# Moving one of GpSimd's two convolution chunks to VectorE in a two-layer convolution kernel

## The chip, the cores and the metric

The kernel runs on one core of a Trainium2 chip, as one launch. The metric is the time of the execution on the device in microseconds (us), the median of several executions. The core has five engines that run side by side and wait for each other by semaphores: TensorE (PE, with its weight loads PEld), VectorE (DVE), ScalarE (ACT), GpSimd (POOL) and SyncE (SP), which here only issues transfers. Each works through its own instructions strictly in the order in which they are written: a wait holds up all that stands behind it on that engine.

## The reference, cut to what matters

The input is 4 images of 384 channels and 128 x 128 pixels. Layer 0 normalises each image by groups of channels, then each pixel over its channels, and makes three tensors q, k and v from it: a 1x1 convolution (a 384 x 384 matrix per pixel) and, on its result, a depthwise 3x3 convolution. q and k give a channel attention per head, which is applied to v; a second layer norm and the input are added. Layer 1 is another normalisation and a depthwise 7x7 convolution. Only the q, k, v part of layer 0 is touched here:

```
x_norm = _layernorm_c(x, ln1_w, ln1_b)          # over the 384 channels of a pixel
q = _dwconv3x3(_conv1x1(x_norm, wq), dwq)
k = _dwconv3x3(_conv1x1(x_norm, wk), dwk)
v = _dwconv3x3(_conv1x1(x_norm, wv), dwv)
out = einsum(softmax(q_hat k_hat^T * scale), v) # q_hat, k_hat: rows of unit length over all pixels
```

## The kernel before

For each of the 4 images the kernel has two stages: first the q, k, v stage, in 16 blocks of 8 image rows (1024 pixels), then the attention stage. After the fourth image comes layer 1, in which GpSimd has no part but three fills at its start, while DVE uses the same kind of fused instruction there (L1519). The q, k, v stage is the one that the change touches.

The 1152 channels of q, k and v are nine **chunks** of 128: chunk m is q, k or v (m % 3) of channel group m // 3, so 2, 5 and 8 are v. `ORDER` is the order in which the chunks go through a block.

- **PE** makes the 1x1 convolution of each chunk as two tiles of 512 pixels, so 18 tiles t = 0..17 for a block, each three matmuls (L962) into one of two PSUM banks. Between them stand the sums for the next block's layer norm (`stats`, L944, 96 small matmuls after tile 10), the spreading of its inverse deviations (`spread`, L953, after tiles 13 and 15), and transposes (`turn`, L975) and products (L982) of the q and k of earlier blocks.
- **ACT** moves each tile to SBUF (`evict_u`, L718), after copying the two halo rows (L714). At tiles given by hand it also does other work: `CENTRE_AT` and `LATE_CENTRE_AT` say at which tile it starts a chunk's 3x3 convolution with the centre tap (`centre`, L729, into one of two PSUM accumulators, called slots); the last two chunks are started at tiles 0 and 2 of the following block. `make_y` (L682, six parts at tiles 4 to 9) prepares the next block's pixels; it signals `y_ready`, for which PE's `stats` wait, behind its sixth part. `evict_turned` (L755) and `square` (L741) serve the earlier block.
- **DVE** adds the other eight taps (`tap`, L1279), one fused multiply-add each. It interleaves the last four taps of one chunk with the first four of the next; a **phase** below is these eight taps. Two instructions of the next block's layer norm (`invert`, L1255 and L1258) stand in the phase numbered `INVERT_IN`. d counts the chunks that DVE convolves. The centre of chunk d waits until chunk d - 2 is done, since they share a slot.
- **POOL** convolves whole chunks by itself (`chunk`): the centre (L619), then for each of eight taps a product (L626) and a sum (L633). It also scales the next block's pixels by their inverse deviation (`normalise`, L606, two halves); tiles 0 and 1 of the next block wait for these.
- **SP** stores the v chunks to DRAM and loads the pixels of the block after next.

After the last block come the taps of the last image row (`tail`, L801 on ACT, L1319 on DVE), the last transposes, the softmax, and then the attention stage, whose first matmuls are L1088.

Of the kernel before, what the change touches and what calls it, by code (L numbers as in the profile page):

```python
# [26 lines left out]
NB = H // RB  # L27
PX = RB * W
TILE = 512
HALVES = PX // TILE  # L30
# [3 lines left out]
TAPS = [(dy, dx) for dy in range(3) for dx in range(3) if (dy, dx) != (1, 1)]  # L34
NT = len(TAPS)

ORDER = (5, 0, 1, 3, 8, 4, 6, 7, 2)
POOL_CHUNKS = (5, 8)
DVE_CHUNKS = tuple(m for m in ORDER if m not in POOL_CHUNKS)
ND = len(DVE_CHUNKS)  # L40
HALF_NT = NT // 2
POOL_OPS = 1 + 2 * NT
TURNS = RB * 6 // 4

CENTRE_AT = (5, 8, 10, 13, 15)
LATE_CENTRE_AT = (0, 2)
Y_AT = 4
STATS_AT = 10
INVERT_IN = 2
ROOT_AT = 12  # L50
SPREAD_AT = (13, 15)
TURN_AT = {7: 0, 8: 1, 9: 2, 11: 3, 12: 4, 14: 5, 16: 6, 17: 7}
# [30 lines left out]
def build(nc, x, w_qkv, dw_qkv, chans, w_avg, w_max, w_mix_ch, w_mix_ky,  # L83
# [3 lines left out]
    with ctx:  # L87
# [327 lines left out]
        def _(sp):  # L415
# [21 lines left out]
            def image(b, last_image):  # L437
# [7 lines left out]
                    sp.dma_start(dst.rearrange("p a n -> p (a n)"), accv[:, g, r0 * W:r1 * W]).then_inc(v_stored[g], 16)  # L445

                def first(n, i, odd, half, idx):
                    sp.wait_ge(pool_step, pool_count(n, 0))
                    sp.sem_inc(passed, 1)
                    store_v(n, i, idx, POOL_CHUNKS[0] // 3)  # L450
                    if i != 0:
                        sp.wait_ge(chunk_done, chunk_count(n - 1, ND - 1))
                        sp.sem_inc(passed, 1)
                        store_v(n - 1, 0 if i == 1 else None if i is None else i - 1, idx - 1, 0)
                    sp.wait_ge(pool_step, pool_count(n, 1))
                    sp.sem_inc(passed, 1)
                    store_v(n, i, idx, POOL_CHUNKS[1] // 3)
                    if i is None or i < NB - 2:

                        sp.wait_ge(u_ready, n * U_TILES + U_TILES)  # L460
                        sp.sem_inc(passed, 1)
                        cols = bass.ds(idx * PX + 2 * PX, PX) if i is None else slice((i + 2) * PX, (i + 3) * PX)
                        sp.dma_start(xin[:, odd], xb[:, :, cols]).then_inc(x_in[odd], 16)

                blocks(sp, b, 2, first)
                sp.wait_ge(chunk_done, chunk_count(b * NB + (NB - 1), ND - 1))
                sp.sem_inc(passed, 1)
                store_v(b * NB + (NB - 1), NB - 1, NB - 1, 0)
                sp.wait_ge(tail_tap, b * (5 * M9) + 5 * M9)
                sp.sem_inc(passed, 1)  # L470
                for g in range(G):
# [120 lines left out]
        def _(pool):  # L592
# [47 lines left out]
            def image(b, last_image):  # L640
                for j in range(HALVES):
                    normalise(b * NB, 0, j)

                def first(n, i, odd, half, idx):
                    chunk(n, i, 0)
                    chunk(n, i, 1, {} if i == NB - 1 else {4: lambda: normalise(n + 1, 1 - odd, 0),
                                                            6: lambda: normalise(n + 1, 1 - odd, 1)})

                blocks(pool, b, 2, first)

# [9 lines left out]
        def _(act):  # L660
# [61 lines left out]
            def centre(n, d, i, odd):  # L722

                m = DVE_CHUNKS[d]
                r0, r1 = rows_of(i)
                s = (odd + d) % 2
                act.wait_ge(chunk_done, chunk_count(n, d) - 2)
                act.wait_ge(u_evicted, n * U_TILES + (HALVES * (ORDER.index(m) + 1) + 2))
                A(ps[:, 2 * s:2 * s + 2, :].rearrange("p a (r w) -> p (a r) w", w=W)[:, r0:r1],  # L729
                  ubuf[:, m, r0 + 1:r1 + 1, 1:W + 1], ACT.Copy, scale=dw[:, m, 4:5]).then_inc(centre_ready, 1)  # L730
# [29 lines left out]
            def image(b, last_image):  # L760
# [35 lines left out]
                    evict_turned(n - 1, None, k)  # L796
                centre(n, ND - 1, None, 1)

                act.wait_ge(pool_step, pool_count(n, 1))
                for m in range(M9):  # L800
                    A(tail[:, m], ubuf[:, m, RB + 1, 1:W + 1], ACT.Copy, scale=dw[:, m, 4:5]).then_inc(tail_centre, 1)  # L801
                for k in range(TURNS):
# [391 lines left out]
        def _(dve):  # L1194
# [65 lines left out]
            def tap(n, i, odd, d, z, after):  # L1260

                m = DVE_CHUNKS[d]
                g, q = m // 3, m % 3
                r0, r1 = rows_of(i)
                s = (odd + d) % 2
                dy, dx = TAPS[z]
                acc = ps[:, 2 * s:2 * s + 2, :].rearrange("p a (r w) -> p (a r) w", w=W)[:, r0:r1]
                dst = (accv[:, g] if q == 2 else accs[:, odd, 2 * g + q])[:, r0 * W:r1 * W].rearrange("p (r w) -> p r w", w=W)
                last = z == NT - 1
                if z == 0:  # L1270
                    dve.wait_ge(centre_ready, n * ND + (d + 1))
                else:
                    dve.wait_ge(tap_done, after)
                if last and q == 2:
                    dve.wait_ge(v_stored[g], n * 16 + 16)
                if last and q != 2 and i not in (0, 1):
                    dve.wait_ge(turned, n * TURNS - TURNS)
                    dve.wait_ge(sq_done, n * (2 * G) + 2 - 2 * G)
                V.scalar_tensor_tensor(out=dst if last else acc, in0=ubuf[:, m, r0 + dy:r1 + dy, dx:dx + W],  # L1279
                                       scalar=dw[:, m, 3 * dy + dx:3 * dy + dx + 1], in1=acc,  # L1280
                                       op0=ALU.mult, op1=ALU.add).then_inc(chunk_done if last else tap_done, 1)

            def image(b, last_image):
# [4 lines left out]
                def first(n, i, odd, half, idx):  # L1288
# [3 lines left out]
                    for d in range(ND):  # L1292
                        cur_chunk = (n, i, odd, d)
                        for z in range(HALF_NT):
                            if prev is not None:
                                tap(*prev, HALF_NT + z, older)
                                if z < HALF_NT - 1:
                                    taken = taken + 1
                                    older = taken
                            if z == 2 and d == INVERT_IN and i != NB - 1:  # L1300
                                invert(n + 1)
                            tap(*cur_chunk, z, newer)
                            taken = taken + 1
# [310 lines left out]
```

## Time and profile before

| | |
|---|---|
| median of 3 runs | 10121.03 us (10119.7 to 10121.47) |
| the profiled execution | 10124.11 us |
| its span, first to last instruction | 10122.3 us |
| busy: PE, DVE, ACT, POOL | 7918.0, 7887.2, 4866.8, 6041.0 us |
| mean granted TensorE clock | 0.881 of full speed |

Busy shares here are means over three kinds of stage: POOL's 60% is nearly all in the four q, k, v stages. Rows of a timeline give the start, the length, the engine, the line, the operation, its operands and shapes, how many consecutive ones the row merges, and in brackets the idle time just before with what ended it.

### The profile page before, as it was taken

The numbers are of one execution on the slowest core, as the hardware profiler recorded it, in microseconds if no ns is written. First come the engines' busy times: TensorE is split into PE (matmuls) and PEld (weight loads), VectorE is DVE, ScalarE is ACT, GpSimd is POOL, SyncE is SP. The second block draws the span as 40 slices with busy tenths as digits, with TensorE's granted clock in tenths as the row PEclk, the third lists the DMA queues.
The fourth block names the chain that finished last, engine by engine and source line by source line (L and its number), as shares of the span: only waits on it lengthen the run. The fifth ranks groups of instructions, "written<-read, shape, count | busy, mean of one in ns | idle before, by whom it ended". The sixth has DMA issues, their size and how long they took to land.

```text
span 10122.3 us, 123620 instructions
## 1 busy us (share of the span) xinstructions
PE 7918.0 (78%) x35840; PEld 4070.5 (40%) x35840; DVE 7887.2 (78%) x8369; ACT 4866.8 (48%) x8731; POOL 6041.0 (60%) x2317
## 2 busy tenths in 40 slices
PE   4676777967767678676776977767769599999999
PEld 2343343434334344343343433434334244444444
DVE  5776776967677678776777877767768799999999
ACT  2444443434445443444444434444444566666666
POOL 4999995079999920999999039999950000000000
PEclk7888888978888888888888988888889699999999
DMA  3000002910000057010000840000016133333333
GB/s 135 29 36 34 29 33 94 307 42 36 33 29 37 27 185 235 27 38 33 29 33 29 273 147 30 34 31 36 33 68 237 40 99 93 97 100 94 97 99 91
DMA packets 656197, 812.91 MB, mean 80 GB/s; under 512 B 25038, under 2 KB 420302, under 8 KB 654293
## 3 DMA queue, kind: packets, MB, share of 16 engines
q1 hardware_dynamic: 655964, 810.11, 24.6%
q8 instruction: 109, 1.79, 0.1%
q14 instruction: 124, 1.02, 0.0%
HBM read 508.02 MB, written 301.99 MB: 80 GB/s over the span
## 4 chain that ended last, share of the span: by engine, by line
issue 37%; POOL 32%; PE 26%; DVE 3%; ACT 1%; DVEq 0%; POOLq 0%; DMA 0%; SPq 0%; ACTq 0%
POOL arena L633 22%; PE ps L1184 12%; POOL arena L626 8%; PE ps L1187 6%; PE ps L1190 3%; PE ps L1088 3%; PE ps L962 1%; ACT arena L883 1%; POOL arena L606 1%; DVE arena L1398 1%; DVE arena L1404 1%; DVE arena L1411 0%; DVE ps L1279 0%; DVE arena L1389 0%; PE ps L1108 0%
## 5 line engine op out<-in xcount | busy, mean ns | idle before, releaser
L1279 DVE SCALAR_TENSOR_TENSOR ps<-arena,dw,ps 128x1024 f32<-128x1024 f32 (+1 forms) x3136 | 3813.9, 1275 | 1691.6 <-ACT ps L729 1674.7
L962 PE MATMUL ps<-arena 128*128 128x512 f32 x6912 | 3426.6, 640 | 1593.1 <-POOL arena L606 1592.9
L626 POOL TENSOR_SCALAR arena<-arena,dw 128x1024 f32<-128x1024 f32 (+1 forms) x1024 | 2891.7, 2827 | 0.0
L962 PEld LDWEIGHTS ps<-arena 128*128 128x128 f32 x6912 | 1340.3, 205 | 2980.9 <-issue 2838.2
L633 POOL TENSOR_TENSOR arena<-arena 128x1024 f32<-128x1024 f32 (+1 forms) x1024 | 2398.6, 2342 | 10.0
L718 ACT ACTIVATE arena<-ps,bias_u 128x512 f32<-128x512 f32 x1152 | 786.7, 683 | 2803.7 <-PE ps L962 2803.7
L606 POOL TENSOR_TENSOR arena<-arena 128x1536 f32<-128x1536 f32 x128 | 437.7, 3421 | 1393.7 <-ACT arena L699 1393.7
L1184 PE MATMUL ps<-arena 128*128 128x512 f16 x5376 | 1233.2, 380 | 14.0 <-ACT arena L906 14.0
L1088 PE MATMUL ps<-arena 128*128 128x512 f32 x2304 | 1052.2, 603 | 5.5 <-ACT arena L834 5.5
L899 ACT ACTIVATE arena<-arena 128x128 f32<-128x128 f32 x1536 | 633.7, 484 | 662.3 <-issue 649.9
L1184 PEld LDWEIGHTS ps<-arena 128*128 128x128 f16 x5376 | 522.1, 97 | 790.2 <-issue 222.5
L1187 PE MATMUL ps<-arena 128*128 128x512 f16 x2688 | 645.9, 379 | 0.0
L975 PEld LDWEIGHTS ps<-ident,arena 128*128 128x128 f32 x3048 | 400.1, 148 | 574.5 <-issue 472.4
L903 ACT ACTIVATE arena<-arena 128x128 f32<-128x128 f32 x1536 | 627.6, 480 | 0.0
L1088 PEld LDWEIGHTS ps<-arena 128*128 128x128 f32 x2304 | 422.2, 192 | 471.5 <-issue 469.9
L729 ACT ACTIVATE ps<-arena,dw 128x1024 f32<-128x1024 f32 (+1 forms) x448 | 497.3, 1110 | 230.8 <-DVE arena L1279 230.8
L975 PE MATMUL ps<-ident,arena 128*128 128x128 f32 x3048 | 483.0, 283 | 148.9 <-ACT arena L755 145.6
L1279 DVE SCALAR_TENSOR_TENSOR arena<-arena,dw,ps 128x1024 f32<-128x1024 f32 (+1 forms) x448 | 567.0, 1266 | 0.4
L982 PE MATMUL ps<-arena 128*128 128x144 f32 (+1 forms) x3072 | 517.8, 306 | 2.3 <-ACT arena L817 2.3
L682 ACT ACTIVATE arena<-arena,cur 128x1024 f32<-128x1024 f32 x384 | 473.8, 1239 | 41.5 <-DVE cur L1285 35.7
L1528 DVE TENSOR_TENSOR arena<-arena 128x1862 f16<-128x1862 f16 x384 | 482.1, 1256 | 0.7 <-DVE arena L1501 0.7
L982 PEld LDWEIGHTS ps<-arena 128*128 128x128 f32 x3072 | 465.6, 196 | 31.4 <-issue 26.8
(177 smaller groups left out, 8020.7 us busy)
## 6 DMA issues: line engine op xcount, KB each, us to landing
arena<-in_x SPq DMA_DIRECT2D x224, 768.0 KB, 5.7
arena<-in_x SPq DMA_DIRECT2D x64, 1536.0 KB, 6.7
arena<-v_scratch SPq DMA_DIRECT2D x128, 768.0 KB, 6.4
x_scratch<-arena SPq DMA_DIRECT2D x128, 768.0 KB, 4.5
arena<-x_scratch SPq DMA_DIRECT2D x384, 256.0 KB, 4.1
out<-arena SPq DMA_DIRECT2D x384, 256.0 KB, 3.0
v_scratch<-arena SPq DMA_DIRECT2D x180, 512.0 KB, 3.1
arena<-in_x SPq DMA_DIRECT2D x12, 2048.0 KB, 7.1
```

Of the source, the lines that this page charges most:

```text
L626: nc.gpsimd.tensor_scalar(part, ubuf[:, m, r0 + dy:r1 + dy, dx:dx + W], dw[:, m, 3 * dy + dx:3 * dy + dx + 1], None, ALU.mult).then_inc(po ...
L633: nc.gpsimd.tensor_tensor(acc, acc, part, ALU.add).then_inc(pool_step, 1)
L718: A(ubuf[:, m, 2 + ROWS_T * j:2 + ROWS_T * (j + 1), 1:W + 1], ps[:, 4 + t % 2, :].rearrange("p (r w) -> p r w", w=W), ACT.Identity, bias=b ...
L899: ins = A(zfull[:, c % 2, b], xg[:, s, b, c, :], ACT.Identity, bias=chb[:, 3, bass.ds(K, 1), b], scale=chb[:, 2, bass.ds(K, 1), b])
L903: A(ypad[:, c % 2, b, PAD:PAD + W], xg[:, s, b, c, :], ACT.Identity, bias=chb[:, 1, bass.ds(K, 1), b], scale=chb[:, 0, bass.ds(K, 1), b])
L962: ins = mm(ps[:, 4 + t % 2, :], wc[:, k, P * m:P * (m + 1)], xin[:, odd, k, TILE * j:TILE * (j + 1)], start=(k == 0), stop=(k == G - 1))
L975: ins = pe.transpose(ps[:, 6, P * (x - xs[0]):P * (x - xs[0] + 1)], accs[:, odd, 2 * g + q, W * r:W * (r + 1)], ident[:])
L982: ins = mm(ps[:, 7, WOFF[a]:WOFF[a] + hi - lo], qT[:, 0, P * a:P * (a + 1)], qT[:, 1, lo:hi], start=(start and a == 0), stop=stop, skip_gr ...
L1088: ins = mm(ps[:, s + a, :], at[:, k, P * a:P * (a + 1)], vin[:, j, k], start=(k == 0), stop=(k == G - 1))
L1184: mm(res, toep[:, c % 2, plane, 0:P], zhi[:, c % 2, :, kx:kx + W], start=(plane == 0), stop=False)
L1187: mm(res, toep[:, c % 2, kx, 0:P], zlo[:, c % 2, :, kx:kx + W], start=False, stop=False)
L1279: V.scalar_tensor_tensor(out=dst if last else acc, in0=ubuf[:, m, r0 + dy:r1 + dy, dx:dx + W], scalar=dw[:, m, 3 * dy + dx:3 * dy + dx + 1 ...
```

## The change

POOL convolves chunk 5 alone. Chunk 8 becomes one of eight chunks of DVE and goes to the end of the order, before chunk 2. ACT starts it like the others, so there are eight centres in a block instead of seven, and their tiles are chosen anew. POOL's two `normalise` halves, which stood inside its second chunk, now stand behind its only one. SP stores chunk 8 when DVE has done it.

```
-ORDER = (5, 0, 1, 3, 8, 4, 6, 7, 2)
-POOL_CHUNKS = (5, 8)
+ORDER = (5, 0, 1, 3, 4, 6, 7, 8, 2)
+POOL_CHUNKS = (5,)
...
-CENTRE_AT = (5, 8, 10, 13, 15)
+CENTRE_AT = (5, 7, 9, 11, 14, 16)
...
-INVERT_IN = 2
+INVERT_IN = 3
...
                 def first(n, i, odd, half, idx):
+                    if i != 0:
+                        for d in (ND - 2, ND - 1):
+                            sp.wait_ge(chunk_done, chunk_count(n - 1, d))
...
                     chunk(n, i, 0)
-                    chunk(n, i, 1, {} if i == NB - 1 else {4: lambda: normalise(n + 1, 1 - odd, 0),
-                                                            6: lambda: normalise(n + 1, 1 - odd, 1)})
+                    if i != NB - 1:
+                        for j in range(HALVES):
+                            normalise(n + 1, 1 - odd, j)
...
-                s = (odd + d) % 2
+                s = (odd * ND + d) % 2
...
-                act.wait_ge(pool_step, pool_count(n, 1))
+                act.wait_ge(pool_step, pool_count(n, 0))
...
-                            if z == 2 and d == INVERT_IN and i != NB - 1:
+                            if z == 0 and d == INVERT_IN and i != NB - 1:
```

The first place is POOL, in the loop over the blocks, where the two halves of `normalise` stand. Before, inside the second chunk:

```order
L633 TENSOR_TENSOR arena<-arena 128x1024 [waits pool_step]
L604 ISA
L606 TENSOR_TENSOR arena<-arena 128x3x512 [waits rs_copied]
L626 TENSOR_SCALAR arena<-arena,dw 128x1024
L631 REGISTER_ALU
L633 TENSOR_TENSOR arena<-arena 128x1024 [waits pool_step]
L626 TENSOR_SCALAR arena<-arena,dw 128x1024
L631 REGISTER_ALU
L633 TENSOR_TENSOR arena<-arena 128x1024 [waits pool_step]
L604 REGISTER_ALU
L606 TENSOR_TENSOR arena<-arena 128x3x512 [waits rs_copied]
```

And now, behind the last sum of the only chunk and ahead of the next block's chunk (lines from 590 on are one lower in the changed file):

```order
L632 TENSOR_TENSOR arena<-arena 128x1024 [waits pool_step]
L603 ISA
L605 TENSOR_TENSOR arena<-arena 128x3x512 [waits rs_copied]
L603 REGISTER_ALU
L605 TENSOR_TENSOR arena<-arena 128x3x512 [waits rs_copied]
L614 ISA
L615 ISA [waits u_evicted]
L616 ISA [waits v_stored1]
L618 TENSOR_SCALAR arena<-arena,dw 128x1024 [waits pool_step]
```

The halves moved from between two products to the end of the block's work, next to each other, and the wait for the next block's first tile follows them at once.

The second place is ACT, in the same loop, from the eviction of tile 9 to the copy of the sums (L689, L690) for the next block. Before:

```order
L718 ACTIVATE arena<-ps,bias_u 128x4x128 [waits u_ready]
L752 REGISTER_ALU
L755 ACTIVATE arena<-ps 128x512 [waits turned,gram_done]
L682 ACTIVATE arena<-arena,cur 128x1024
L713 REGISTER_ALU [waits chunk_done]
L714 ACTIVATE arena<-arena 128x2x128 [waits u_evicted]
L717 REGISTER_ALU
L718 ACTIVATE arena<-ps,bias_u 128x4x128 [waits u_ready]
L688 REGISTER_ALU
L689 ACTIVATE sqm<-ps 128x128 [waits stat_ready]
L690 ACTIVATE mu<-ps,zero 128x128
```

And now:

```order
L755 ACTIVATE arena<-ps 128x512 [waits turned,gram_done]
L727 REGISTER_ALU
L729 ACTIVATE ps<-arena,dw 128x1024 [waits u_evicted,chunk_done]
L682 ACTIVATE arena<-arena,cur 128x1024
L713 REGISTER_ALU [waits chunk_done]
L714 ACTIVATE arena<-arena 128x2x128 [waits u_evicted]
L717 REGISTER_ALU
L718 ACTIVATE arena<-ps,bias_u 128x4x128 [waits u_ready]
L688 REGISTER_ALU
L689 ACTIVATE sqm<-ps 128x128 [waits stat_ready]
L690 ACTIVATE mu<-ps,zero 128x128
```

The third of the centres (L729) has moved ahead of the sixth part of `make_y` (L682), the one that signals `y_ready`; that part now stands behind the centre's wait for `chunk_done`. PE's own order of instructions is the same in both kernels.

## Rows read from the trace of the kernel before

**Rows 1.** The waits over the whole span: waiter, releaser, us in total, times, longest

```profile
DVE ps L1279 <- ACT ps L729: 1674.7, 129, 26.3
PE ps L962 <- POOL arena L606: 1592.9, 124, 20.6
```

**Rows 2.** Busy time of each engine in one block, clock, DMA share, GB/s

```profile
902.72:998.10 95.38, 68.16 (x317) 37.66 (x316) 68.93 (x58) 43.19 (x69) 94.81 (x37) 0.86 0.09 33
```

**Rows 3.** Timeline of POOL over the same block: its two chunks' first operations

```profile
902.72 2.84 POOL L619 TENSOR_SCALAR arena<-arena,dw 128x1024 f32<-128x1024 f32 x1 [0.21 <-POOL arena L633]
...
947.11 2.84 POOL L619 TENSOR_SCALAR arena<-arena,dw 128x1024 f32<-128x1024 f32 x1 [0.21 <-POOL arena L633]
...
998.10 2.84 POOL L619 TENSOR_SCALAR arena<-arena,dw 128x1024 f32<-128x1024 f32 x1 [0.21 <-POOL arena L633]
```

**Rows 4.** Groups by line and shape: count, busy us, mean ns, idle before

```profile
L1279 DVE SCALAR_TENSOR_TENSOR ps<-arena,dw,ps 128x1024 f32<-128x1024 f32 x2940 | 3599.7, 1283 | 1483.0 <-ACT ps L729 1467.6
...
L606 POOL TENSOR_TENSOR arena<-arena 128x1536 f32<-128x1536 f32 x128 | 437.7, 3421 | 1393.7 <-ACT arena L699 1393.7
...
L1519 DVE SCALAR_TENSOR_TENSOR arena<-ps,arena 128x512 f32<-128x512 f32 x384 | 286.3, 746 | 3.2 <-PE ps L1190 3.2
```

**Rows 5.** Timeline of DVE in the block: three phases' first taps

```profile
923.12 8.56 DVE L1279 SCALAR_TENSOR_TENSOR ps<-arena,dw,ps 128x1024 f32<-128x1024 f32 x7
...
932.78 7.38 DVE L1279 SCALAR_TENSOR_TENSOR ps<-arena,dw,ps 128x1024 f32<-128x1024 f32 x6
...
943.74 8.57 DVE L1279 SCALAR_TENSOR_TENSOR ps<-arena,dw,ps 128x1024 f32<-128x1024 f32 x7
```

**Rows 6.** Timeline of DVE in the first block, whose chunks have seven rows

```profile
160.68 5.92 DVE L1279 SCALAR_TENSOR_TENSOR ps<-arena,dw,ps 128x896 f32<-128x896 f32 x5 [26.14 <-ACT ps L729]
...
185.28 7.63 DVE L1279 SCALAR_TENSOR_TENSOR ps<-arena,dw,ps 128x896 f32<-128x896 f32 x7
...
193.88 7.63 DVE L1279 SCALAR_TENSOR_TENSOR ps<-arena,dw,ps 128x896 f32<-128x896 f32 x7
```

**Rows 7.** Timeline of DVE at the end of the first image's last block

```profile
1649.44 5.26 DVE L1279 SCALAR_TENSOR_TENSOR ps<-arena,dw,ps 128x1024 f32<-128x1024 f32 x4
...
1661.63 11.90 DVE L1319 SCALAR_TENSOR_TENSOR arena<-arena,dw 128x128 f32<-128x128 f32 x45 [5.52 <-ACT arena L801]
```

**Rows 8.** Timeline of ACT in the same stretch

```profile
1658.86 2.74 ACT L801 ACTIVATE arena<-arena,dw 128x128 f32<-128x128 f32 x9 [17.77 <-POOL arena L633]
1661.51 1.13 ACT L741 ACTIVATE arena<-arena,zero 128x1024 f32<-128x1024 f32 x1
...
1682.43 0.39 ACT L811 ACTIVATE arena<-arena,zero 128x128 f32<-128x128 f32 x1
```

**Rows 9.** Timeline of PE: the first matmuls of the attention stage

```profile
1705.86 18.71 PE L1088 MATMUL ps<-arena 128*128 128x512 f32 x36 [1.41 <-ACT arena L834]
```

**Rows 10.** Timeline of ACT in the block: a part of make_y, a centre

```profile
926.87 1.26 ACT L682 ACTIVATE arena<-arena,cur 128x1024 f32<-128x1024 f32 x1
...
932.90 1.12 ACT L729 ACTIVATE ps<-arena,dw 128x1024 f32<-128x1024 f32 x1 [0.34 <-DVE arena L1279]
```

**Rows 11.** Timeline of PE in the block

```profile
895.07 5.06 PE L962 MATMUL ps<-arena 128*128 128x512 f32 x6 [7.33 <-POOL arena L606]
...
929.13 2.83 PE L944 MATMUL ps<-arena,to_row 128*32 128x128 f32 x96
...
945.65 0.60 PE L975 MATMUL ps<-ident,arena 128*128 128x128 f32 x4
...
946.90 2.74 PE L962 MATMUL ps<-arena 128*128 128x512 f32 x6
```

**Rows 12.** Busy time of each engine, and clock, in stretches of the last block

```profile
1620.00:1624.00 4.00, 0.87 (x4) 0.69 (x4) 3.96 (x4) 3.44 (x5) 4.00 (x3) 0.90 0.00 0
...
1636.00:1640.00 4.00, 3.67 (x15) 3.67 (x16) 4.00 (x5) 0.90 (x3) 4.00 (x2) 0.50 0.00 0
1640.00:1642.00 2.00, 0.96 (x7) 0.72 (x5) 1.97 (x2) 1.09 (x1) 2.00 (x2) 0.94 0.00 0
```

More of the change, by code:

```diff
@@ L447, in first @@
                 def first(n, i, odd, half, idx):
+                    if i != 0:
+                        for d in (ND - 2, ND - 1):
+                            sp.wait_ge(chunk_done, chunk_count(n - 1, d))
+                            sp.sem_inc(passed, 1)
+                            store_v(n - 1, 0 if i == 1 else None if i is None else i - 1, idx - 1, DVE_CHUNKS[d] // 3)
                     sp.wait_ge(pool_step, pool_count(n, 0))
@@ L450, in first @@
                     store_v(n, i, idx, POOL_CHUNKS[0] // 3)
[L451 to L457, printed above, removed]
                     if i is None or i < NB - 2:
@@ L465, in image @@
                 blocks(sp, b, 2, first)
-                sp.wait_ge(chunk_done, chunk_count(b * NB + (NB - 1), ND - 1))
-                sp.sem_inc(passed, 1)
-                store_v(b * NB + (NB - 1), NB - 1, NB - 1, 0)
+                for d in (ND - 2, ND - 1):
+                    sp.wait_ge(chunk_done, chunk_count(b * NB + (NB - 1), d))
+                    sp.sem_inc(passed, 1)
+                    store_v(b * NB + (NB - 1), NB - 1, NB - 1, DVE_CHUNKS[d] // 3)
                 sp.wait_ge(tail_tap, b * (5 * M9) + 5 * M9)
@@ L1264, in tap @@
                 r0, r1 = rows_of(i)
-                s = (odd + d) % 2
+                s = (odd * ND + d) % 2
                 dy, dx = TAPS[z]
```

## Prediction

> **What bounds the kernel now.** I read the table of waits first, since DVE and PE are both busy for 78% of the span and neither figure says who sets the pace. In the table [rows 1] PE waits 1592.9 us for POOL's normalisation, 124 times, so about twice per block in 64 blocks; DVE waits 1674.7 us for ACT's centres. The second wait is a consequence of the first: ACT starts a centre only after it has evicted PE's tile. The question is then why the normalisation is late, and the busy times of one block answer it [rows 2]: of 95.38 us POOL is busy for 94.81, PE for 68.16, DVE for 68.93, ACT for 43.19. The timeline of POOL shows the same without a gap [rows 3]: a chunk starts at 902.72, the second at 947.11, the next block's first at 998.10. So POOL sets the pace of the q, k, v stages at 95.38 us a block, and a block elsewhere has 26 us to spare.
>
> **What leaves POOL.** One chunk takes 947.11 - 902.72 = 44.4 us [rows 3]; a half of the normalisation 3.42 [rows 4]. POOL's block falls to 44.4 + 6.8 = 51.2 us, so it can't be the bound by its sum any more.
>
> **What DVE takes on.** A phase (eight taps) lasts 932.78 - 923.12 = 9.66 us, and the one with the two layer-norm instructions 943.74 - 932.78 = 10.96, so these cost 1.3 [rows 5]. Eight phases and those two make 8 x 9.66 + 1.3 = 78.6 us a block, 16.8 less than POOL's 95.4. These phases ran with POOL busy. Would they be shorter with POOL idle? A tap of 1024 elements lasts 1283 ns; a fused instruction from PSUM and SBUF of 512 elements, in a part of the program where POOL does nothing, 746 [rows 4]. The pitch of taps is 8.60 / 8 = 1.075 us for 896 elements [rows 6] and 9.66 / 8 = 1.208 for 1024, so 1.04 ns an element, and 1283 - 512 x 1.04 = 750 ns would be expected at 512. The 4 ns of difference leave nothing to gain.
>
> One price that a page gives is far off here. On the move itself, the chunk's 44.4 us become 9.66, a ratio of 4.6. The Trainium skill, GPSIMD Engine Reference, section Key points, calls VectorE structurally about twice as fast for elementwise work; by that the chunk would take 22.2 us on DVE, the block 91.1, and 61 blocks would save 4.3 us each, for a time near 9,860. The row decides: a tap here is one fused instruction on DVE and two instructions on POOL, which the page's ratio for one operation doesn't count.
>
> **Whether ACT and PE can feed that pace.** ACT gets one more centre, 1.12 us [rows 10], and is busy for 44 of 78.6. PE's instructions and their order stay. Its 68.16 us [rows 2] hold some cold matmuls: behind a wait six take 5.06 us, later 2.74 [rows 11]. But ACT does its work in order, and each centre waits until DVE has done the chunk two places back; that is now the normal state, so I followed the queue from centre to centre. Between two centres ACT has 9.66 us for two tiles (10.96 for three of them, once), and most intervals hold 6 to 8 us of ACT and PE work. One place is tight, the one shown in the order of ACT. The last part of make_y now stands behind the third centre, and from it a chain runs to the fifth centre: chunk 0 done at 0; centre and part, 1.12 + 1.26, to 2.4 [rows 10]; PE from the start of the sums (929.13) to the end of the transposes behind tile 14 (945.65 + 0.60), 17.1, to 19.5 [rows 11]; ACT's eviction, some 0.6, to 20.1. The fifth centre may start when chunk 2 is done, 9.66 + 10.96 = 20.6 us after chunk 0, and DVE needs it two pitches (2.4 us) later, so the latest start without a stall is 20.6 + 2.4 - 1.1 = 21.9. At full clock there are 1.8 us to spare. Before the sums, though, PE stands idle, since ACT sits at the third centre; if it restarts cold, the first six matmuls' worth of work costs 5.06 - 2.74 = 2.3 us more [rows 11], and the chain misses by 0.5. Bounds for this stall: nothing (PE stays warm) and 2.8 (two such stretches cold). I take 0.5 us in each of the 14 looped blocks of an image that have the chain and a predecessor, 7 us an image, as one cold restart is what the rows show behind a wait.
>
> **Edits that cost nothing.** The normalisation now waits for POOL's chunk. That chunk starts at the block's tile 1 and takes 44.4 us; between tile 1 and tile 13, which releases the first half, stand five centres, some 53 us (five phases and the work around them), so POOL is free some 9 us too early. ACT's copies for the halves come over 10 us before tiles 0 and 1 are due, and a half takes 3.42 [rows 4]. Without that cover each us late would be a us a block. The layer-norm pair stands in phase 3 instead of 2, behind a centre that waits for the same copy. SP's stores of chunk 8 come behind DVE instead of POOL; the load behind them still starts at the block's last tile, over 20 us before its pixels are read.
>
> **The sum for one image**, from DVE's first tap (160.68 [rows 6]) to the first matmul of the attention stage (1705.86 [rows 9]): 1545.2 us before. After:
> - First block, 896 elements: four taps, 4/5 of 5.92 = 4.7, seven phases of 193.88 - 185.28 = 8.60, and 1.3 [rows 6]: 66.2.
> - Second block: one phase of mixed shapes, 9.1, seven of 9.66, and 1.3: 78.0.
> - Thirteen blocks of 8 x 9.66 + 1.3 = 78.58: 1021.5.
> - Last block, 8 x 9.66 = 77.3, and the last chunk's four taps alone: DVE ends at 1661.63 - 5.52 = 1656.11, so five taps take 6.67, four 5.5 [rows 7].
>
> That is 1248.5 to the end of the taps. Behind it, before, ACT waited 17.77 us for POOL [rows 8]; now POOL is done long before. ACT starts the last centre 16.3 us ahead of the end (a phase, 5.5 and a pitch), then the tail's centres (2.74) and the squares and evictions, 1682.43 - 1661.51 = 20.9 [rows 8], and is through 8.5 us behind the end; the tail's taps take 11.9 [rows 7], which covers that. From there to the attention stage 1705.86 - 1682.43 = 23.4, as before. So 1248.5 + 11.9 + 23.4 = 1283.8, plus 7 of stalls: 1290.8, a saving of 254.4 us an image, 1018 in four (I take the other three images like the first). The profiled execution took 10124.11 (its span 10122.3), so 9106.5; the runs' median, 10121.03, is 3.1 below it, which makes 9103.4. I predict 9105 us.
>
> **The rivals.**
> - *The clock drops at each of ACT's waits.* PE idles some 16 us of every 78.6, in pieces. In the last block, where DVE already sets the pace, the granted clock goes down to 0.50 (1.2 GHz) when PE has run out of work, and is 0.50 still in a stretch in which PE is busy for 3.67 of 4 us, before it rises [rows 12]. Two or more cold stretches in the chain cost 1 to 3 us a block: up to 4 x 14 x 2.8 = 157 us instead of 28, 9,160 to 9,260.
> - *Slower than before: PE stays at 1.2 GHz and becomes the bound.* PE's warm work is about 63 us a block (68.16 [rows 2] less 2.3 for each of two cold starts); cold it is 5.06 / 2.74 = 1.85 times that, 116 us, 21 more than now: some 11,400. It decides from the point where 61% of the work is cold (63 x (1 + 0.85 x 0.61) = 95.4). Against it: behind a wait of 7.33 us six matmuls were cold and the following ones at full clock [rows 11], and the clock rose once PE was busy without a pause [rows 12], so a PE that becomes the bound warms itself. The Trainium skill, TensorE: Matmul & The Clock Gate, section What's actually happening, says that the throttled state is the default and activity lifts it; the trace agrees, 0.50 to 0.94 [rows 12].
> - *Another hand-over gates DVE:* POOL's normalisation behind its chunk, or ACT's queue, by 4 to 8 us a block: 61 blocks make 240 to 490 us, 9,320 to 9,570. The covers above speak against it.
> - *A chunk costs DVE more than a phase.* At half of POOL's 44.4 us the block is 91.1 and the time 9,860; the seven chunks that DVE has now cost 9.66 each, in the same form, so I give it under 1%.
> - *DVE gains by POOL's absence.* For 27 us of a block POOL is idle. If taps were 3% faster there, 0.8 us a block, 50 us in all, 9,050; [rows 4] speak against it.
> - *The bound was not POOL.* If ACT or PE were behind the waits, nothing would change, about 10,120. POOL's row without a gap excludes it nearly.
>
> **Chances.** The forecast, 9,050 to 9,160: 70%. Cold chain: 18%. Another hand-over, or a dearer chunk: 7%. Below 9,050: 3%. No change or slower: 2%. The range 9,050 to 9,260 holds the first two, 88%. A measurement of this kernel tells some 0.2% (20 us) from no change: faster 0.975, same 0.01, slower 0.015.
>
> **What the changed profile would show.** Right: blocks of 78 to 80 us, DVE busy for over 95% of a block, POOL for 51 and idle with a wait for its tile or ACT's copy; PE's waits for the normalisation nearly gone, ACT's waits for DVE's chunks (L729) grown. Wrong: DVE still waiting for centres by several us a block, at the fifth above all (then the chain from make_y is the bound), PE waiting for POOL at tile 0, or taps off 1.28 us.

## The result and the profile after

The changed kernel takes 9067.6 us, the median of 4 runs (9067.16 to 9069.15); the kernel before, in runs beside them, 10120.67. The ratio is 0.896, with a 95% interval of 0.8944 to 0.8975: 10.4% less time. The forecast was 9105 us, with a range of 9050 to 9260. The profiled execution took 9067.75 us (span 9065.9) at a mean granted clock of 0.939, before 0.881.

The busy times of two blocks in a row, cut at L1255, answer to [rows 2]; the columns are length, PE, PEld, DVE, ACT, POOL, clock, DMA share and GB/s.

```profile
806.30:884.73 78.43, 67.48 (x319) 38.02 (x318) 78.11 (x67) 44.27 (x71) 50.97 (x19) 0.96 0.11 40
884.73:963.16 78.43, 67.52 (x319) 37.99 (x318) 78.11 (x67) 44.30 (x71) 50.97 (x19) 0.96 0.11 40
```

A block lasts 78.43 us instead of 95.38. DVE is busy for 78.11 of them, with gaps of some 0.3 that lie between one instruction and the next; POOL, which had no gap before, now works for 50.97. The bound has moved from POOL to DVE.

The waits over the span, as in [rows 1] (waiter, releaser, us, times, longest):

```profile
POOL arena L605 <- ACT arena L699: 2252.4, 123, 468.9
ACT ps L729 <- DVE arena L1279: 1458.1, 480, 6.6
POOL arena L618 <- ACT arena L718: 879.5, 64, 14.7
...
DVE ps L1279 <- ACT ps L729: 104.8, 4, 26.2
...
PE ps L962 <- POOL arena L605: 6.0, 4, 1.5
```

The two waits of [rows 1] have all but gone: PE waits 6.0 us for the normalisation instead of 1592.9, and DVE's 104.8 us are four waits, one at the start of each image, instead of 129. In the loop DVE never waits for a centre. In their place ACT waits for DVE (480 times, 3 us each) and POOL for ACT, which costs nothing, as neither is the bound.

DVE's timeline answers to [rows 5]. The row at 794.11 begins a plain phase; the one at 803.78 begins the phase with the layer norm's pair of instructions.

```profile
794.11 8.57 DVE L1279 SCALAR_TENSOR_TENSOR ps<-arena,dw,ps 128x1024 f32<-128x1024 f32 x7
...
803.78 2.61 DVE L1279 SCALAR_TENSOR_TENSOR ps<-arena,dw,ps 128x1024 f32<-128x1024 f32 x2
806.30 0.28 DVE L1255 SCALAR_TENSOR_TENSOR var<-sqm,mu 128x128 f32<-128x128 f32 x1
806.61 0.95 DVE L1258 RECIPROCAL std<-var 128x128 f32<-128x128 f32 x1
807.49 5.96 DVE L1279 SCALAR_TENSOR_TENSOR ps<-arena,dw,ps 128x1024 f32<-128x1024 f32 x5
...
814.55 8.56 DVE L1279 SCALAR_TENSOR_TENSOR ps<-arena,dw,ps 128x1024 f32<-128x1024 f32 x7
```

A phase takes 803.78 - 794.11 = 9.67 us, as before; the one with the pair 814.55 - 803.78 = 10.77, so the pair costs 1.10.

The place that the prediction called tight, from the third centre (794.23) to the fifth (814.67), on ACT:

```profile
794.23 1.12 ACT L729 ACTIVATE ps<-arena,dw 128x1024 f32<-128x1024 f32 x1 [3.83 <-DVE arena L1279]
795.28 1.23 ACT L682 ACTIVATE arena<-arena,cur 128x1024 f32<-128x1024 f32 x1
...
803.90 1.12 ACT L729 ACTIVATE ps<-arena,dw 128x1024 f32<-128x1024 f32 x1 [0.50 <-DVE arena L1279]
...
813.10 0.59 ACT L755 ACTIVATE arena<-ps 128x512 f32<-128x512 f32 x1
814.67 1.12 ACT L729 ACTIVATE ps<-arena,dw 128x1024 f32<-128x1024 f32 x1 [0.98 <-DVE arena L1279]
```

And on PE (its rows answer to [rows 11]):

```profile
788.26 1.11 PE L975 MATMUL ps<-ident,arena 128*128 128x128 f32 x4 [3.52 <-ACT arena L755]
789.17 1.80 PE L982 MATMUL ps<-arena 128*128 128x144 f32 x6
790.77 3.20 PE L962 MATMUL ps<-arena 128*128 128x512 f32 x6
796.56 2.83 PE L944 MATMUL ps<-arena,to_row 128*32 128x128 f32 x96 [2.59 <-ACT arena L682]
...
802.44 0.98 PE L982 MATMUL ps<-arena 128*128 128x144 f32 x6
```

The busy times of two of these stretches, with the columns of [rows 2], so that the granted clock is the third figure from the end:

```profile
788.26:789.37 1.11, 1.11 (x5) 1.11 (x6) 1.11 (x2) 1.11 (x2) 1.11 (x2) 0.51 0.00 0
796.56:799.39 2.83, 2.83 (x97) 2.63 (x97) 2.83 (x4) 0.83 (x2) 2.83 (x2) 1.00 0.00 0
```

PE waits twice here. Behind the first wait, of 3.52 us, it is slow: four transposes take 1.11 us where they take 0.60 in [rows 11], at a granted clock of 0.51, the lower of the two levels (1.2 GHz). That slow stretch ends inside tile 10 (3.20 us). Behind the second wait, 2.59 us for make_y's last part, the sums take 2.83 us as in [rows 11], at a clock of 1.00 (2.4 GHz). ACT reaches the fifth centre 0.98 us before DVE is done with chunk 2.

PE makes 60 sets of sums inside a block, and 51 of them go like this. The other nine run in part at the lower clock and take 4.15 to 4.49 us. One of them (mean clock 0.65), and ACT's third and fifth centre around it:

```profile
2241.11 4.21 PE L944 MATMUL ps<-arena,to_row 128*32 128x128 f32 x96 [2.95 <-ACT arena L682]
```

```profile
2238.78 1.12 ACT L729 ACTIVATE ps<-arena,dw 128x1024 f32<-128x1024 f32 x1 [3.83 <-DVE arena L1279]
...
2259.75 1.12 ACT L729 ACTIVATE ps<-arena,dw 128x1024 f32<-128x1024 f32 x1
```

The fifth centre then starts 20.97 us behind the third, and ACT has nothing left to wait for; DVE still waits in none of the nine.

### The profile page after: what moved, and what is told of

Its sections match the earlier page's. It is cut to its first block, busy times and chain, and to the rows that moved or that the text cites. A ratio compares the mean times of both kernels' runs of the same rounds, so it can differ in the third digit from the quotient of the medians.

```text
span 9065.9 us, 122639 instructions
## 1 busy us (share of the span) xinstructions
PE 7882.2 (87%) x35840; PEld 4093.8 (45%) x35840; DVE 8461.3 (93%) x8881; ACT 4933.6 (54%) x8795; POOL 3254.5 (36%) x1229
## 4 chain that ended last, share of the span: by engine, by line
issue 48%; PE 29%; DVE 20%; ACT 1%; POOL 1%; DVEq 1%; DMA 0%; SPq 0%; ACTq 0%; POOLq 0%
DVE ps L1279 15%; PE ps L1184 13%; PE ps L1187 6%; PE ps L1190 4%; PE ps L1088 3%; PE ps L962 1%; DVE arena L1279 1%; ACT arena L883 1%; DVE arena L1398 1%; DVE arena L1404 1%; DVE arena L1411 1%; DVE arena L1389 0%; PE ps L1108 0%; POOL arena L632 0%; DVE rstd L1383 0%
## 5 line engine op out<-in xcount | busy, mean ns | idle before, releaser
L1279 DVE SCALAR_TENSOR_TENSOR ps<-arena,dw,ps 128x1024 f32<-128x1024 f32 (+1 forms) x3584 | 4340.1, 1274 | 123.7 <-ACT ps L729 104.8
L962 PE MATMUL ps<-arena 128*128 128x512 f32 x6912 | 3257.2, 613 | 57.5 <-ACT arena L718 51.6
L962 PEld LDWEIGHTS ps<-arena 128*128 128x128 f32 x6912 | 1304.6, 199 | 1357.2 <-issue 1287.4
L625 POOL TENSOR_SCALAR arena<-arena,dw 128x1024 f32<-128x1024 f32 (+1 forms) x512 | 1449.3, 2834 | 0.0
L729 ACT ACTIVATE ps<-arena,dw 128x1024 f32<-128x1024 f32 (+1 forms) x512 | 569.0, 1111 | 1458.2 <-DVE arena L1279 1458.1
L632 POOL TENSOR_TENSOR arena<-arena 128x1024 f32<-128x1024 f32 (+1 forms) x512 | 1205.4, 2354 | 5.0
L1088 PE MATMUL ps<-arena 128*128 128x512 f32 x2304 | 1050.6, 602 | 5.5 <-ACT arena L834 5.5
L975 PE MATMUL ps<-ident,arena 128*128 128x128 f32 x3048 | 507.3, 292 | 393.9 <-ACT arena L755 393.3
L982 PE MATMUL ps<-arena 128*128 128x144 f32 (+1 forms) x3072 | 606.8, 342 | 149.3 <-ACT arena L755 147.0
L1279 DVE SCALAR_TENSOR_TENSOR arena<-arena,dw,ps 128x1024 f32<-128x1024 f32 (+1 forms) x512 | 648.5, 1267 | 0.1
L1088 PEld LDWEIGHTS ps<-arena 128*128 128x128 f32 x2304 | 421.7, 191 | 469.9 <-issue 468.5
L982 PEld LDWEIGHTS ps<-arena 128*128 128x128 f32 x3072 | 533.7, 221 | 198.1 <-ACT arena L755 194.1
L618 POOL TENSOR_SCALAR arena<-arena,dw 128x1024 f32<-128x1024 f32 (+1 forms) x64 | 180.9, 2826 | 879.5 <-ACT arena L718 879.5
L682 ACT ACTIVATE arena<-arena,cur 128x1024 f32<-128x1024 f32 x384 | 470.4, 1230 | 34.9 <-DVE cur L1285 34.9
```

The costliest lines, as they stand in the source:

```text
L625: nc.gpsimd.tensor_scalar(part, ubuf[:, m, r0 + dy:r1 + dy, dx:dx + W], dw[:, m, 3 * dy + dx:3 * dy + dx + 1], None, ALU.mult).then_inc(po ...
L632: nc.gpsimd.tensor_tensor(acc, acc, part, ALU.add).then_inc(pool_step, 1)
L962: ins = mm(ps[:, 4 + t % 2, :], wc[:, k, P * m:P * (m + 1)], xin[:, odd, k, TILE * j:TILE * (j + 1)], start=(k == 0), stop=(k == G - 1))
L975: ins = pe.transpose(ps[:, 6, P * (x - xs[0]):P * (x - xs[0] + 1)], accs[:, odd, 2 * g + q, W * r:W * (r + 1)], ident[:])
L982: ins = mm(ps[:, 7, WOFF[a]:WOFF[a] + hi - lo], qT[:, 0, P * a:P * (a + 1)], qT[:, 1, lo:hi], start=(start and a == 0), stop=stop, skip_gr ...
L1088: ins = mm(ps[:, s + a, :], at[:, k, P * a:P * (a + 1)], vin[:, j, k], start=(k == 0), stop=(k == G - 1))
```

## The experiments

Nine kernels were run. Lines in their rows are shifted by up to 15 against the changed kernel, by the lines that an edit adds or takes away. Runs of the kernel before, on the same chips, gave 10123.9 to 10126.6 us.

**POOL's chunk cut short.** The question is whether POOL, at work for 51 us of a block, slows DVE or holds the pace. POOL's chunk keeps the centre and two of its eight taps.

```diff
-POOL_OPS = 1 + 2 * NT
+NP = 2
+POOL_OPS = 1 + 2 * NP
...
-                for z in range(NT + 1):
-                    if z < NT:
+                for z in range(NP + 1):
+                    if z < NP:
```

> The changed kernel, but GpSimd's chunk has the centre and only two of its eight taps (the other six of chunk 5 are left out). GpSimd's work falls from 51 to about 20 us a block. Theory, VectorE is the bound and its taps don't feel GpSimd: 9068 +- 10 us, blocks of 78.4 us, tap pitch unchanged at 1.208 us. Rival, taps are some 3% faster while GpSimd is idle: about 9030. Rival, GpSimd still paces some hand-over: shorter by 100 us or more.

Measured: 9068.94 us against 9067.6. In its busy times by block POOL falls to 20 us and nothing else moves:

```profile
806.00:884.43 78.43, 67.46 (x317) 37.64 (x316) 78.11 (x67) 44.24 (x71) 20.05 (x7) 0.96 0.11 40
```

So POOL holds nothing any more, and DVE's taps are not slower beside POOL's work. The rival "DVE gains by POOL's absence" falls with it, as far as the taps go.

**The sums made two and three times.** The chain that the prediction timed (centre and make_y's part, sums, three tiles, evictions, fifth centre) is lengthened by a known amount: `stats` writes its sums twice, or three times, into the same place. Nothing else changes.

```diff
-                for v, src in enumerate((xin[:, odd], ysq)):
+                for v, src in [vs for vs in enumerate((xin[:, odd], ysq)) for _ in range(3)]:
```

Twice:

> The changed kernel with the 96 small matmuls of the layer-norm sums done twice (2.83 us more on TensorE in each block, same values). In the changed kernel's trace ScalarE is ready for the fifth centre 19.5 us after chunk 0 is done, 1.0 us before it may start, and 1.3 more are covered by two taps: 2.3 us of slack. Theory, the chain from make_y to the fifth centre is the nearest other bound: stall of 0.5 us in 56 blocks, 30 us, and some 15 for the four starts of an image: about 9115. Rival, the slack is over 6 us: 9085. Rival, the chain is already the bound: 158 us and the starts, about 9240.

Three times:

> As e_sums2 with the sums done three times (5.66 us more in each block). Theory: stall of 3.4 us in 56 blocks, 190 us, and some 35 for the starts: about 9295. Rival with over 6 us of slack: 9105. Rival, the chain already the bound: 317 us and the starts, about 9420.

Measured: 9111.7 and 9306.1 us, so 44 and 238 more than the changed kernel. The second extra set of sums costs 4.4 times as much as the first. DVE's waits for centres come to 135.3 and 278.7 us, where the changed kernel has 104.8, so they make 30.5 of the 44 and 174 of the 238; the rest is in the main DVE's wait for the longer sums themselves, ahead of the layer norm's pair (10 and 41 us). DVE at the fifth centre with two sets:

```profile
827.41 6.06 DVE L1279 SCALAR_TENSOR_TENSOR ps<-arena,dw,ps 128x1024 f32<-128x1024 f32 x5 [0.19 <-ACT ps L729]
```

With three sets (rows: a block from one L1255 to the next; then DVE at the fourth centre and at the fifth):

```profile
758.00:839.35 81.35, 71.01 (x509) 42.03 (x508) 78.39 (x67) 44.71 (x70) 50.99 (x19) 0.98 0.11 40
```

```profile
842.73 6.05 DVE L1279 SCALAR_TENSOR_TENSOR ps<-arena,dw,ps 128x1024 f32<-128x1024 f32 x5 [2.10 <-ACT ps L729]
...
853.02 6.06 DVE L1279 SCALAR_TENSOR_TENSOR ps<-arena,dw,ps 128x1024 f32<-128x1024 f32 x5 [0.53 <-ACT ps L729]
```

The chain exists, and with one set more it ends where the prediction put it: in most blocks DVE waits at the fifth centre alone. With two sets more the fourth centre, which the prediction didn't time, is late as well. And the chain has more slack than the prediction gave it. The three sets take 8.07 us of PE (below), one set 2.83, so each more is 2.62. By these rows the slack at the fifth centre is 2.62 - 0.19 = 2.4 us, or 5.24 - 2.10 - 0.53 = 2.6, and at the fourth 5.24 - 2.10 = 3.1. The block shown is one of the shorter ones: where the three sets run in part at the lower clock (9.46 us and more), a block lasts up to 82.37.

**The same three sums, with make_y a tile earlier.** This asks where the chain begins. If it begins at the third centre because make_y's last part stands behind it, the part moved ahead of that centre must give the lost time back.

```diff
-Y_AT = 4
+Y_AT = 3
```

> The sums three times, as in the run before it with 9306 us, but each of make_y's six parts one tile earlier, so that the sixth no longer stands behind the third centre's wait. Theory (the chain that is tight begins at that centre because the part which releases the sums is queued behind it): PE may begin the sums some 3 to 4 us earlier, which is more than the 2.6 us a block that DVE waited, so the loop's blocks fall from 80.7 back to 78.4 to 78.6 us, and only the four image starts keep some of the longer sums: 9085 to 9130 us. Rival (PE's amount of work or ACT's queue as a whole is what was late, wherever make_y stands): blocks stay at 80 to 81 us, 9270 to 9310 us.

Measured: 9094.83 us in one run, 211 less than with make_y in its old place. ACT and PE at the same place in the block, ACT first:

```profile
793.83 1.23 ACT L682 ACTIVATE arena<-arena,cur 128x1024 f32<-128x1024 f32 x1
...
799.96 1.12 ACT L729 ACTIVATE ps<-arena,dw 128x1024 f32<-128x1024 f32 x1 [3.83 <-DVE arena L1279]
```

```profile
796.30 3.40 PE L962 MATMUL ps<-arena 128*128 128x512 f32 x6
799.64 8.07 PE L944 MATMUL ps<-arena,to_row 128*32 128x128 f32 x288
```

make_y's last part (793.83) now runs while ACT would wait, and the sums start behind tile 10 without a pause, where they waited 2.57 us in the run before. A block is 78.69 us with three times the sums. PE's amount of work was never late; the order on ACT was. This is the hand-over that the second place of the change's order shows, and it decides as soon as the chain grows by more than its slack.

**The normalisation put back inside POOL's chunk.** The prediction called its new place, behind the chunk, free. The counter-test puts the two halves where they were, between the chunk's products.

```diff
-                    chunk(n, i, 0)
-                    if i != NB - 1:
-                        for j in range(HALVES):
-                            normalise(n + 1, 1 - odd, j)
+                    chunk(n, i, 0, {} if i == NB - 1 else {4: lambda: normalise(n + 1, 1 - odd, 0),
+                                                            6: lambda: normalise(n + 1, 1 - odd, 1)})
```

> The changed kernel with the two halves of the normalisation put back inside GpSimd's chunk (behind its fifth and seventh product), as they stood in its second chunk before. The first half can't start before ScalarE's copy, about 53 us after the chunk's start, so the chunk ends some 25 us after that copy instead of waiting for nothing, and tile 0 of the next block can't be moved to SBUF before. Theory: ScalarE is held some 7 us at tile 0, of which about 5 are covered, so 1 to 3 us a block and 60 to 180 us in all: 9130 to 9250. Rival, the place of the halves doesn't matter: 9068. Rival, GpSimd's chunk and the next block's become one loop: 10 us a block or more, over 9650.

Measured: 9222.87 us, 155 more than behind the chunk. The rows show a block, DVE, and one line of the waits. The block is one of the longer ones; from the third of an image on they last 80.0 to 81.7 us.

```profile
777.56:859.34 81.78, 68.37 (x319) 39.50 (x318) 78.30 (x68) 44.75 (x71) 50.94 (x20) 0.92 0.10 39
```

```profile
858.03 6.06 DVE L1277 SCALAR_TENSOR_TENSOR ps<-arena,dw,ps 128x1024 f32<-128x1024 f32 x5 [3.16 <-ACT ps L727]
```

```profile
ACT arena L712 <- POOL arena L632: 470.4, 60, 10.5
```

Here POOL stands in its chunk and waits for the copy of the inverse deviations. The chunk ends late, ACT waits for it 60 times with its halo copies (7.8 us each), and a centre behind them makes DVE wait 3.16 us. So the hand-over between POOL and ACT can gate DVE, as the third rival said; in the place that the change chose it doesn't.

**Two taps fewer on DVE.** If DVE is the bound, leaving out a quarter of its taps must give their time back up to the next bound. DVE makes six of eight taps, POOL still eight.

```diff
-NT = len(TAPS)
+NT = len(TAPS) - 2
+NP = len(TAPS)
```

> The changed kernel with six instead of eight taps in each of VectorE's chunks (two taps left out). VectorE's own work falls from 78.4 to 8 x 6 x 1.208 + 1.1 = 59 us a block. Theory, the chain from make_y to the fifth centre (19.5 us against two phases of 7.25, 1.1 and 1.3 of cover) and TensorE with 63 to 67 us are next: blocks of 64 to 68 us, 8190 to 8430. Rival, nothing else is near: blocks of 59 us, about 7890.

Measured: 8142.44 us, a block 64.22. The taps left out are 16 x 1.208 = 19.3 us a block, and 14.2 came back. DVE waits again, at the fifth centre and at the first:

```profile
825.13 3.67 DVE L1280 SCALAR_TENSOR_TENSOR ps<-arena,dw,ps 128x1024 f32<-128x1024 f32 x3 [1.37 <-ACT ps L730]
...
856.67 3.67 DVE L1280 SCALAR_TENSOR_TENSOR ps<-arena,dw,ps 128x1024 f32<-128x1024 f32 x3 [2.30 <-ACT ps L730]
```

With these waits 3.67 of the missing 5.1 us are found; another 0.9 is the first instruction of the layer norm's pair, which takes 1159 ns here on the mean instead of 284 (last section). That confirms the bound; ACT's and PE's hand-overs come next, some 14 us a block below DVE's pace. The time lies 48 us below the interval that was given; taps that fall away at the ends of the images are a likely part of that, not shown.

**Before, with half of POOL's second chunk.** The counterpart in the kernel before: if POOL was the bound there, work taken from it alone must shorten the block. Its second chunk keeps four of eight taps.

```diff
+                nt = NT - 4 * c
-                for z in range(NT + 1):
-                    if z < NT:
+                for z in range(nt + 1):
+                    if z < nt:
```

> The kernel before with four instead of eight taps in GpSimd's second chunk (the other four are left out; the halves of the normalisation stand behind its third and fourth product). Theory, GpSimd alone was the bound before: each tap of 5.2 us comes off every block, 4 x 5.2 = 20.8 us, blocks of 74.6, 64 x 20.8 = 1330 us less: about 8790. Rival, TensorE, ScalarE or VectorE were close behind it: blocks stay over 80 us, over 9100.

Measured: 8949.21 us, 1175 less than before, with DVE's work untouched. That POOL was the bound is shown. The size was missed by 159 us: a block is 76.31 us, not 74.6, as POOL, once faster, waits for its tile.

```profile
800.91:877.22 76.31, 66.03 (x319) 36.95 (x318) 69.16 (x59) 43.30 (x70) 74.28 (x29) 0.96 0.11 41
```

```profile
832.82 2.84 POOL L620 TENSOR_SCALAR arena<-arena,dw 128x1024 f32<-128x1024 f32 x1 [1.75 <-ACT arena L719]
```

On the mean the looped blocks last 76.7 us, where they lasted 95.6: 18.9 of the 20.8 us that were worked out came off. The 1.9 us in 61 blocks make 116 of the 159; where the other 43 are stays open.

**Chunk 8 shared between the two engines.** After the change DVE is full and POOL idles for 27 us of a block. So chunk 8 is cut by rows: DVE convolves its first rows, POOL, behind the normalisation, the last 3 or 4 of 8.

```diff
 POOL_CHUNKS = (5,)
+SHARED = 8
+SPLIT = RB - 4
+POOL_PARTS = (5, SHARED)
...
-            return (1 if i == 0 else 0), RB
+            return (1 if i == 0 else 0), SPLIT if m == SHARED else RB
...
                             normalise(n + 1, 1 - odd, j)
+                    chunk(n, i, 1)
```

Three rows:

> The changed kernel, but chunk 8 is shared: GpSimd convolves its last three rows of eight, behind the normalisation, and VectorE the others. VectorE: eight taps of 640 elements at 0.81 instead of 1.21 us, 3.2 us less, blocks of 75.2; GpSimd 44.4 + 6.9 + some 19 = 70. Theory, VectorE is the bound: 61 blocks x 3.2 = 195 us less, about 8870. Rival, the shorter phases (7 to 8 us) leave ScalarE too late at the centres of the block's start, where it needs 8.3 us: up to 1 us a block is lost, 8930. Rival, GpSimd's chunk 5 starts too late for the next normalisation: no gain, 9068 or more.

Four rows:

> As e_split3 with four rows of chunk 8 on GpSimd. VectorE: taps of 512 elements at 0.675 us, 4.3 us less, blocks of 74.1; GpSimd 44.4 + 6.9 + some 24 = 75.2, so the two meet. Theory, GpSimd is the bound again at 75.2 to 76: about 8850 to 8920. Rival, GpSimd's sum doesn't matter: 8805.

Measured: 8912.46 us with three rows (ratio to before 0.8804, interval 0.8789 to 0.8818), and 8848.12 with four (8846.44 to 8848.6; ratio 0.8739, interval 0.8725 to 0.8754). Four rows beat both kernels: 219 us, 2.4%, below the changed one. A block with three rows, then with four:

```profile
822.19:898.02 75.83, 65.79 (x317) 36.77 (x316) 75.51 (x67) 43.81 (x70) 69.69 (x37) 0.98 0.11 41
```

```profile
824.26:899.41 75.15, 67.10 (x318) 37.71 (x317) 74.83 (x67) 43.99 (x72) 74.79 (x37) 0.95 0.11 42
```

With four rows DVE (74.83) and POOL (74.79) are both full, so this cut is level; the time lies 2 us below the interval that was given, which had POOL alone as the bound. With three, DVE is the bound, and the run came out 42 us above what theory gave it; the last section shows why.

## Why the prediction was right, point by point

- **What bounds the kernel.** Right: POOL before, shown by the half chunk taken from it (1175 us), DVE after, shown by the taps left out (925 us) and by POOL's light chunk (no change).
- **What DVE takes on.** 78.6 us a block were predicted and 78.43 measured. The phase was exact, 9.67 for 9.66. The pair was put at 1.3 and costs 1.10: 0.2 in 60 blocks, 12 us of the sum.
- **Whether ACT and PE can feed that pace.** The chain was right, with its start at the third centre and the fifth as the first to be late; the term made of it, 0.5 us in 56 blocks, 28 us, was mis-sized: it is nothing. The step that failed is "if it restarts cold, the first six matmuls' worth of work costs 5.06 - 2.74 = 2.3 us more", together with the 1.8 us of slack set against it. There is a cold restart, but in 51 of 60 cases it comes behind PE's first wait (788.26) and falls on transposes and a tile that nobody waits for; the sums behind the second wait run in 2.83 us, at full clock. From the third centre to the fifth 814.67 - 794.23 = 20.4 us pass, with 0.98 of waiting at the end, so the chain takes 19.5, where the prediction had 20.1 at full clock and 22.4 behind a cold restart. With the 1.3 us until DVE needs the centre (21.9 - 20.6 in the prediction) that is a slack of 2.3, near the 2.4 to 2.6 of the two runs with more sums. In the other nine cases the restart does fall on the sums, and the slack covers it: the chain takes 20.97 us in the block shown, 1.5 more and not 2.3.
- **Edits that cost nothing.** Right: POOL was free 8.7 us before the copy for its first half came (9 had been worked out), as the timeline of POOL shows.

```profile
810.61 3.45 POOL L605 TENSOR_TENSOR arena<-arena 128x1536 f32<-128x1536 f32 x1 [8.69 <-ACT arena L699]
818.09 3.43 POOL L605 TENSOR_TENSOR arena<-arena 128x1536 f32<-128x1536 f32 x1 [4.03 <-ACT arena L699]
```

  The cover is real: in the place inside the chunk the same two halves cost 155 us.
- **The end of an image.** Right: behind the last tap the tail's taps follow without a gap, and ACT, whose evictions end at 1415.06 + 0.60 = 1415.66, waits for them (DVE, ACT and PE at the end of the first image, to be read beside [rows 7 to 9]).

```profile
1407.67 11.90 DVE L1319 SCALAR_TENSOR_TENSOR arena<-arena,dw 128x128 f32<-128x128 f32 x45
```

```profile
1415.06 0.60 ACT L755 ACTIVATE arena<-ps 128x512 f32<-128x512 f32 x1 [0.85 <-PE ps L975]
1419.67 0.40 ACT L811 ACTIVATE arena<-arena,zero 128x128 f32<-128x128 f32 x1 [4.01 <-DVE arena L1319]
```

```profile
1444.23 17.08 PE L1088 MATMUL ps<-arena 128*128 128x512 f32 x36 [1.41 <-ACT arena L834]
```

- **The sum.** From the first tap (161.50) to the attention stage (1444.23) an image takes 1282.7 us; 1283.8 was worked out without the stall, 1290.8 with it. The profiled execution fell by 10124.11 - 9067.75 = 1056.4 where 1017.6 was predicted. Towards the 39 us between them the stall makes 28 and the pair 12. Against that, the way from the tail's last tap to the attention stage takes 24.7 us instead of 23.4, some 5 in four images, and 4 us came off outside the stages that were summed.
- **The rivals.** The cold chain came in nine of 60 cases and cost nothing: the mean clock in a block is 0.96, above the 0.86 of [rows 2]. That PE stays at 1.2 GHz and becomes the bound is far off, at 67.5 of 78.4 us. Its work at full clock was put too low at 63 us: 67.5 less the 1.8 that the slow stretch shown costs (1.11 - 0.60, 1.80 - 0.98 and 3.20 - 2.74) is 65.7, an estimate from these rows. A dearer chunk on DVE is refuted by the phase. DVE does gain by POOL's absence, but in the pair, 12 us (last section), and not in the taps.

## What to carry to other kernels

Where an engine works without a gap while the others wait for it, compare one piece of work on it and on its neighbour before moving it: here a chunk cost 44.4 us on POOL and, but for a centre of 1.12 on ACT, 9.66 on DVE, and the best of the cuts tried was the one at which both are full, found by adding the rows of the two, not by moving a whole piece. Behind such a move, the next loss sits in the order on an engine that is far from full: follow each wait to what is queued behind it, and work out how much it may slip; a step that releases another engine belongs ahead of a wait, not behind it. A cold restart of PE costs only if it falls on work that somebody waits for, and only what the slack there doesn't cover, so place it on the timeline before adding it to a chain.

## What the runs showed of the hardware that was not expected

One small instruction of DVE takes up to four times as long on the mean (1145 ns against 284), by what POOL does beside it. It is L1255, which reads two tiles in SBUF (`sqm` and `mu`). Its group, by line and shape, in the kernel before, after, and with four shared rows:

```profile
L1255 DVE SCALAR_TENSOR_TENSOR var<-sqm,mu 128x128 f32<-128x128 f32 x64 | 39.9, 623 | 51.3 <-ACT mu L690 51.3
```

```profile
L1255 DVE SCALAR_TENSOR_TENSOR var<-sqm,mu 128x128 f32<-128x128 f32 x64 | 18.2, 284 | 50.3 <-ACT mu L690 50.3
```

```profile
L1270 DVE SCALAR_TENSOR_TENSOR var<-sqm,mu 128x128 f32<-128x128 f32 x64 | 73.3, 1145 | 50.5 <-ACT mu L702 50.5
```

After the change it runs while POOL waits (the 8.69 us above), and takes 284 ns. In the kernel with four shared rows POOL is never idle. There it begins in the midst of a sum of POOL's and ends 0.2 us behind it (POOL, then DVE):

```profile
778.18 2.37 POOL L643 TENSOR_TENSOR arena<-arena 128x1024 f32<-128x1024 f32 x1
```

```profile
779.45 1.26 DVE L1270 SCALAR_TENSOR_TENSOR var<-sqm,mu 128x128 f32<-128x128 f32 x1
```

A product of POOL's delays it too, but not to its end. In the kernel with six taps the two begin together, and the instruction ends 1.58 us ahead of the product (POOL, then DVE):

```profile
814.31 2.83 POOL L626 TENSOR_SCALAR arena<-arena,dw 128x1024 f32<-128x1024 f32 x1
```

```profile
814.31 1.25 DVE L1256 SCALAR_TENSOR_TENSOR var<-sqm,mu 128x128 f32<-128x128 f32 x1
```

The eleven traces hold 704 of these instructions, and they leave little room for another cause:

- 388 begin while POOL is idle: each takes 281 to 293 ns.
- 149 begin within a sum of POOL's: 137 of them end 0.15 to 0.18 us behind that sum, however much of it was left, and the other 12, all but one of them begun in its last 0.07 us, 1.23 to 1.24 us behind it, within the next product.
- 167 begin within a product: 102, begun late in it, take 281 to 288 ns; 63, begun with more than 1.87 us of it left, all end 1.58 to 1.59 us ahead of the product's end; two, begun in its last 0.12 us, end behind the sum that follows.

The taps, which read one operand from PSUM, keep 1.28 us beside POOL and without it (the first experiment). The Trainium skill, SBUF — State Buffer, section SBUF: two separate sides, says that a DVE instruction with two inputs from SBUF and a GpSimd instruction that reads SBUF exclude each other: whichever starts first holds the shared ports for its whole length. POOL's sums agree with that. Its products hold DVE only up to 1.58 us before their end, and there the measurement decides, as far as POOL's spans, which are rough, can show it.

The same instruction in the phase of the kernel before from which the prediction took the pair's 1.3 us:

```profile
940.06 0.47 DVE L1255 SCALAR_TENSOR_TENSOR var<-sqm,mu 128x128 f32<-128x128 f32 x1
```

That is 0.19 us more than 0.28, the whole difference between 1.3 and 1.10. The other miss that fits is the run with three shared rows: there the instruction takes 1039 ns on the mean, 0.75 us more than after the change, in 60 blocks 45 us, where the run was 42 above its theory. Within that run the blocks follow the instruction: from one to the next they last 75.8 us where it takes 0.87, and 76.7 where it takes 1.75. So the delay costs its full length where DVE is the bound. No run moved the pair to a moment at which POOL is idle there, so what that would give back is not shown.
